# DRAM scratch of the stacked queries and keys laid out by stack row, in a transformer block chain on one core

### Which function is being tuned?

```python
q = (x @ Wq + bq).reshape(B, S, N_HEAD, HEAD_DIM).transpose(0, 2, 1, 3)
k = (x @ Wk + bk).reshape(B, S, N_HEAD, HEAD_DIM).transpose(0, 2, 1, 3)
v = (x @ Wv + bv).reshape(B, S, N_HEAD, HEAD_DIM).transpose(0, 2, 1, 3)
scores = jnp.einsum('bhqd,bhkd->bhqk', q / math.sqrt(HEAD_DIM), k)
scores = scores + attention_bias
scores = jnp.where(src_mask, -jnp.inf, scores.astype(jnp.float32))
probs = jax.nn.softmax(scores, axis=-1).astype(v.dtype)
ctx = jnp.einsum('bhqk,bhkd->bhqd', probs, v)
```

### Which lines change?

The scratch is laid out as [part, half of the heads, row in the strip of 32, pair of heads, position]. A row of a stack then lies in DRAM as 4 pairs x 256 positions x 4 bytes, 4 KB in one piece, and each read takes one such piece for a partition. Each of the writes is now four DMAs of 128 KB in pieces of 1 KB. In k_stack the head of the pair is the outer index, so the four pairs of a half lie side by side in a partition; the score matmul takes its 512 columns as two runs of 256. Semaphore counts follow, with those in the first batch and in ScalarE's waits changed in the same way.

```diff
@@ -811,6 +811,7 @@
     STACKED = 16 * 3 * TERMS
+    WRITTEN = 16 * 2 * DC
...
-        k_stack = sb("b_k_stack", [TERMS * STRIP, NH // 2, 2, S], F32R)
-        q_rows = nc.dram_tensor("q_rows", [P, 2, DC, S], F32, kind="Internal").ap()
-        k_rows = nc.dram_tensor("k_rows", [P, 2, DC, S], F32, kind="Internal").ap()
+        k_stack = sb("b_k_stack", [TERMS * STRIP, 2, NH // 2, S], F32R)
+        q_rows = nc.dram_tensor("q_rows", [2, DC, STRIP, IN_CHUNK, S], F32, kind="Internal").ap()
+        k_rows = nc.dram_tensor("k_rows", [2, DC, STRIP, IN_CHUNK, S], F32, kind="Internal").ap()
...
+            def write(rows_, part, done):
+
+                for h in range(2):
+                    for m in range(DC):
+                        sp.dma_start(rows_[h, m].rearrange("r n s -> n r s"),
+                                     part[:, h, m, :].bitcast(F32)).then_inc(done, 16)
+
             def write_keys(b):
                 wait_apart(sp, q["k_lo"], b + 1)
-                sp.dma_start(k_rows, k_part[:, :, :, :].bitcast(F32)).then_inc(k_out, 16)
+                write(k_rows, k_part, k_out)
 
             def write_queries(b):
                 wait_apart(sp, q["q_lo"], b + 1)
-                sp.dma_start(q_rows, q_part[:, :, :, :].bitcast(F32)).then_inc(q_out, 16)
+                write(q_rows, q_part, q_out)
 
             def stack_keys(m):
                 for term, part in enumerate(K_TERMS):
                     for j in range(2):
                         lo = STRIP * term + HD * j
-                        src = k_rows[:, part, m, :].rearrange("(n j d) s -> j d n s", j=2, d=HD)
-                        sp.dma_start(k_stack[lo:lo + HD, IN_CHUNK * m:IN_CHUNK * (m + 1), j, :].bitcast(F32),
-                                     src[j]).then_inc(stacked[m], 16)
+                        sp.dma_start(k_stack[lo:lo + HD, j, IN_CHUNK * m:IN_CHUNK * (m + 1), :].bitcast(F32),
+                                     k_rows[part, m, HD * j:HD * (j + 1)]).then_inc(stacked[m], 16)
 
             def stack_queries(m):
                 for term, part in enumerate(Q_TERMS):
-                    src = q_rows[:, part, m, :].rearrange("(n r) s -> r n s", r=STRIP)
                     lo = STRIP * term
                     sp.dma_start(q_stack[lo:lo + STRIP, IN_CHUNK * m:IN_CHUNK * (m + 1), :].bitcast(F32),
-                                 src).then_inc(stacked[m], 16)
+                                 q_rows[part, m]).then_inc(stacked[m], 16)
...
-                wait_apart(sp, k_out, 16 * b + 16)
+                wait_apart(sp, k_out, WRITTEN * b + WRITTEN)
                 stack_keys(0)
                 next_bias(1)
-                wait_apart(sp, q_out, 16 * b + 16)
+                wait_apart(sp, q_out, WRITTEN * b + WRITTEN)
                 stack_queries(0)
...
-                pe.matmul(ps[:, S_BANK + x % 4, :], q_stack[:, pair, c * P:(c + 1) * P],
-                          k_stack[:, pair, :, :].rearrange("p j s -> p (j s)"), start=True, stop=True).then_inc(score_mm, 1)
+                pe.matmul(ps[:, S_BANK + x % 4, :].rearrange("p (j s) -> p j s", j=2), q_stack[:, pair, c * P:(c + 1) * P],
+                          k_stack[:, :, pair, :], start=True, stop=True).then_inc(score_mm, 1)
```

More of the change, by code:

```diff
@@ L963, in _ @@
             write_queries(0)
-            sp.wait_ge(k_out, 16)
+            sp.wait_ge(k_out, WRITTEN)
             stack_keys(0)
-            sp.wait_ge(q_out, 16)
+            sp.wait_ge(q_out, WRITTEN)
             stack_queries(0)
@@ L1162, in q_high @@
                 if x > 0:
-                    act.wait_ge(q_out, 16 * (seq(i, x) - 1))
+                    act.wait_ge(q_out, WRITTEN * (seq(i, x) - 1))
                 for m in range(DC):
@@ L1171, in k_high @@
                 if x > 0:
-                    act.wait_ge(k_out, 16 * (seq(i, x) - 1))
+                    act.wait_ge(k_out, WRITTEN * (seq(i, x) - 1))
                 for m in range(DC):
```

### What does the profiler show before the change?

One profiled execution on the slowest core, in us unless ns is written; L12 is line 12 of the kernel. 1 busy time (PEld: TensorE's weight loads), 2 busy tenths in 40 slices (PEclk: granted clock), 3 DMA queues, 4 the chain that ended last, 5 costly groups with the idle time before them and its releaser, 6 DMA issues. The chain is left out here.

```text
span 941.3 us, 20923 instructions
## 1 busy us (share of the span) xinstructions
PE 793.2 (84%) x5813; PEld 667.0 (71%) x5814; DVE 642.8 (68%) x2184; ACT 600.6 (64%) x1282; POOL 593.4 (63%) x464
## 2 busy tenths in 40 slices
PE   3669878879737787998989889988988799999996
PEld 2658667667535566777667677766765699999996
DVE  4367998998726476888768778777876545555542
ACT  2036555556316586898868788887877556666662
POOL 1134665666576586878877787887872256666653
PEclk9589989899968899999989999999999799999999
DMA  8610111000049988999998999999980000000000
GB/s 280 192 34 21 39 46 42 25 24 24 13 156 268 270 229 254 273 275 273 286 263 249 260 278 267 273 272 278 267 251 2 1 23 22 23 22 22 22 17 28
DMA packets 125761, 137.99 MB, mean 147 GB/s; under 512 B 12748, under 2 KB 115060, under 8 KB 125588
## 3 DMA queue, kind: packets, MB, share of 16 engines
q1 hardware_dynamic: 123668, 133.26, 48.7%
q10 hardware_dynamic: 1728, 3.15, 1.0%
q0 software_dynamic: 320, 1.05, 0.3%
HBM read 112.48 MB, written 21.00 MB: 142 GB/s over the span
## 5 line engine op out<-in xcount | busy, mean ns | idle before, releaser
L1332 POOL TENSOR_TENSOR b_bias<-b_bias,b_mask_sum 128x1024 f32<-128x1024 f32 x128 | 302.0, 2381 | 92.5 <-DMA b_bias<-in_fside_Bx16xSxS 89.5
L1182 ACT ACTIVATE b_prob<-b_prob,b_lowest 128x256 f32<-128x256 f32 x512 | 223.1, 504 | 8.6 <-DVE b_lowest L1268 8.6
L1268 DVE CUSTOM_DVE_ANT_0 b_prob<-ps,b_bias 128x256 f32<-128x256 f32 x512 | 190.6, 420 | 11.9 <-PE ps L1087 6.1
L1100 PE MATMUL ps<-ident,b_prob 128*128 128x128 f32 x1024 | 162.6, 282 | 15.1 <-ACT b_prob L1182 9.5
L1100 PEld LDWEIGHTS ps<-ident,b_prob 128*128 128x128 f32 x1024 | 128.7, 145 | 46.7 <-issue 14.6
L1087 PE MATMUL ps<-b_k_stack,b_q_stack 96*128 96x512 f32 x256 | 122.7, 482 | 39.9 <-DMA b_q_stack<-q_rows 33.3
L1189 ACT ACTIVATE b_pT<-ps 128x512 f32<-128x512 f32 x160 | 95.4, 596 | 67.3 <-PE ps L1100 64.7
L1276 DVE COPY b_pT<-ps 128x512 f32<-128x512 f32 x96 | 66.0, 687 | 36.3 <-PE ps L1100 36.0
L1087 PEld LDWEIGHTS ps<-b_k_stack,b_q_stack 96*128 96x128 f32 x256 | 50.5, 198 | 45.4 <-issue 33.9
L379 PE MATMUL ps<-c_h_part,w_ff 128*128 128x256 f32 x256 | 74.2, 290 | 0.8 <-DVE c_h_part L1491 0.8
L381 PE MATMUL ps<-c_h_part,w_ff 128*128 128x256 f32 x256 | 73.4, 287 | 0.0
(11 more groups left out here) (201 smaller groups left out, 2066.7 us busy)
## 6 DMA issues: line engine op xcount, KB each, us to landing
b_bias<-in_fside_Bx16xSxS SPq DMA_DIRECT2D x64, 1024.0 KB, 7.8
b_k_stack<-k_rows SPq DMA_DIRECT2D x192, 64.0 KB, 3.1
b_q_stack<-q_rows SPq DMA_DIRECT2D x96, 128.0 KB, 5.9
k_rows<-b_k SPq DMA_DIRECT2D x16, 512.0 KB, 6.0
q_rows<-b_q SPq DMA_DIRECT2D x16, 512.0 KB, 3.5
x_lane<-in_x SPq DMA_DIRECT2D x16, 256.0 KB, 2.7
out<-c_rot SPq DMA_DIRECT2D x16, 256.0 KB, 2.1
b_x_rows<-x SPq DMA_DIRECT2D x15, 256.0 KB, 6.7
```

The lines of the kernel that those rows point to most:

```text
L1100: last = pe.transpose(ps[:, T_BANK + x % 2, j * P:(j + 1) * P], prob[:, x % NP_, j * P:(j + 1) * P], t["ident"][:, :])
L1182: act.activation(prob[:, r, j * S:(j + 1) * S], prob[:, r, j * S:(j + 1) * S], ACT.Exp, bias=lowest[:, r, j:j + 1], scale=-1.0).then_inc(e ...
L1268: dve.tensor_tensor_reduce(prob[:, r, j * S:(j + 1) * S], ps[:, S_BANK + x % 4, j * S:(j + 1) * S], bias[:, g, 2 * p + j, c, :], -1.0, 3.0 ...
L1332: pool.tensor_tensor(bias[:, g, :, c, :], bias[:, g, :, c, :], mask_sum[l][:, c:c + 1, :].to_broadcast([P, GH, S]), ALU.add).then_inc(bias ...
```

### How long did it take before?

| | |
|---|---|
| median of 3 runs | 944.07 us (943.11 to 945.72) |
| the profiled execution's own time | 943.05 us |
| its span | 941.3 us |
| mean granted TensorE clock | 0.94 of full speed |
| TensorE busy | 793.2 us (84%) |
| VectorE, ScalarE, GpSimd busy | 642.8, 600.6, 593.4 us |
| score matmuls, L1087 | x256, mean 482 ns |
| DMA packets | 125761, 137.99 MB |
| k_stack reads, each 64 KB | x192, median 3.1 us to landing |
| q_stack reads, each 128 KB | x96, median 5.9 us to landing |
| k_rows writes, each 512 KB | x16, median 6.0 us to landing |
| q_rows writes, each 512 KB | x16, median 3.5 us to landing |
| bias loads, each 1024 KB | x64, median 7.8 us to landing |

### What did the forecast say?

The prediction took TensorE's wait for q_stack, a chain on one DMA queue, as the path. Reads 0.8 us earlier, less 0.1 for writes and 0.35 for issues, over 15 batches save about 5 us: 939 us, range 926 to 951 us.

### Faster or slower?

The kernel now needs 10.8% more time.

The changed kernel takes 1044.27 us (median of 4 runs, 1043.21 to 1045.93), against 943.59 us for the kernel before beside it (942.27 to 945.72). The ratio is 1.1079, with a 95% interval of 1.1054 to 1.1104. The span of the profiled execution grows from 941.3 to 1041.5 us.

What follows compares the result with a forecast made beforehand.

Steps and rivals of the forecast that it cites:

- the score matmuls' wait for q_stack is the path: Attention stage: TensorE lost 32.3 us in 13 waits for q_stack (300 to 700 us), the path on which the change acts.
- the smaller pieces of the writes cost about 0.1 us: Scratch writes: 256 pieces of 4 KB become 1024 of 1 KB, queued behind 1 MB of bias; about 0.1 us lost.
- three more issues of 0.35 us would delay the key reads: DMA queue: key reads start about 0.7 us later in every second batch, 0.35 us on average.
- the other side of the prediction: Reads slow from landing in 16 or 32 partitions or from issues: no gain, about 952 us; slower by over 0.3%: 0.32.
- larger reads give more than the writes lose, about 5 us net: Stack reads and scratch writes: 0.8 - 0.1 - 0.35 = 0.35 us per batch over 15 batches, about 5 us.
- 0.8 us in 15 batches: Reads mixed with bias: 4 KB pieces recover most of 3.3 us against 2.3 us, an estimated 0.8 us earlier per batch.
- the score matmul reads two runs of keys at no cost: Score matmul: reading its keys in two runs of 256 columns was taken as free.
- The clock, which was left out of the sum: A shorter wait may also keep the clock up; not counted, no size given.

### Why was the prediction wrong?

The main cause: each write of the scratch ran on 4 of the 16 DMA engines. The change gives the DRAM side of a write the shape 4 pairs x 32 rows x 256, with the 4 outermost. In the changed kernel the writes ran at 96 GB/s with a DMA share of 0.27, and the packet records show four packets under way at a time. With 32 rows outermost the stretch of the writes, with bias beside them, showed 349 to 373 GB/s, a share of 1.05 to 1.10 and 17 packets at a time. With 32 rows outermost in the same writes, and nothing else changed, the kernel took 937.53 us in place of 1044.27 us. With a 4 x 32 DRAM side alone, put into the kernel before by one unused row behind each 32, it took 1051.26 us, beside 939.99 us without. The late writes held back the reads of the queries behind them, and TensorE's wait for q_stack grew by 71.5 us.

The Trainium skill states this rule in the page "DMA: Bandwidth & Descriptors", section "Why a DMA increments its semaphore by 16 and not by 1": the engine count is the largest number up to 16 that divides, on both sides, the size of the slowest dimension that isn't of size 1, and each engine that takes part adds one to the semaphore. The trace agrees: sides of 128 partitions and 4 pairs give 4, at a quarter of the share, and the packets under 512 B differ by 12 for each write between the forms with 4 and with 32 outermost. Dimensions that are neither 4 nor a multiple of 16 were not tried, so what the rule says of other divisors no run here shows.

Point by point:

- **That the score matmuls' wait for q_stack is the path: right.** TensorE's wait for it grew from 33.3 to 104.8 us. With the longer busy time at the lower clock (793.2 to 820.0 us), that is 98.3 of 100.2 us of span.
- **That the smaller pieces of the writes cost about 0.1 us: this is the step that failed.** The write was priced by its bytes and pieces, at the rate of all engines, and the order of its dimensions was not looked at. At 96 GB/s, on four engines, the 1 MB per batch needs 10.9 us; at 349 GB/s it would need 3.0 us. The reads of the queries were issued 11.5 us after the first write of q_rows in the batch that was followed. Later reads were slow too: a key read of 64 KB went from 3.1 to 6.4 us to landing, and took 3.6 us with 32 outermost in the writes, which reads as waiting behind the backlog of the four. The smaller pieces and the added issues, without the order of dimensions, cost a ratio of 1.0113, about 10 us.
- **That three more issues of 0.35 us would delay the key reads: right in kind, for pieces of 1 KB with 128 outermost.** The 7 to 11 us that the other side of the prediction gave for late issues and smaller writes hold the 10 us measured for the two together. The delay itself was misjudged, at 0.7 us in every second batch. Before, the key reads followed that closely, 0.66 to 0.72 us behind the first issue of q_rows, in three batches besides the first; with four writes in pieces of 1 KB they came 2.11 to 2.30 us behind it in these three, 1.4 to 1.6 us later. In the changed kernel the issues themselves were held back: in the batches followed, four writes of q_rows took 4.98 us to issue, against 1.75 us for four with 32 outermost.
- **That larger reads give more than the writes lose, about 5 us net: in line with the run in which all engines write.** The changed kernel with 32 rows outermost in its writes took 937.53 us against 939.99 us, and the ratio of 0.9923 (0.9883 to 0.9964) makes it some 7 us. That is near the forecast, but the terms are not confirmed one by one. The kernel before with writes in pieces of 1 KB took 950.45 us, so what else changed returned 13 us, where the prediction had 0.8 us in 15 batches, 12 us. The prediction's count of the pieces was half of what it should be: 768 of 1 KB that become 192 are those for one half of the heads, 384 KB of keys and 384 KB of queries, and a batch has 1536 that become 384. Its 0.8 us was worked out for one half. The order inside k_stack gives none of it (1.0024). The reads of 4 KB remain, and the grouping of the writes by pair; these two were not run apart, so the gain of the reads alone is argued and not shown.
- **That the score matmul reads two runs of keys at no cost: right.** It took 480 ns with that order alone, and the kernel 941.57 us beside 939.99 us (ratio 1.0024, 1.0002 to 1.0047).
- **The strongest way to the other side** named the landing partitions of the reads and the late issues, for 952 us. The mechanism that came was not among the ways considered: the time of 1044.27 us lies 93 us above the range of 926 to 951 us.
- **The clock, which was left out of the sum:** after 6.58 us of idle time TensorE ran at 0.50 of full speed in the next stretches, and its mean granted clock fell from 0.94 to 0.89. The same instructions were busy 26.8 us longer, and that is part of the loss.

### What carries over to other kernels?

Price a DMA by the outermost dimension of both of its sides before its bytes: where that was 4 here, the writes ran at about a quarter of the rate. A rearrangement on the DRAM side that puts a small dimension first can be undone by cutting the transfer along that small dimension. That leaves the larger one outermost; here the pieces and the number of issues stayed the same, and the time went from 1044.27 to 937.53 us. When a kernel that is held up by transfers shows a lower DMA share than before, look for a share near a simple fraction (0.27 of 1.07 here) and for the count of small packets, which tells the engines per transfer.

### What was not expected of the hardware?

- A DRAM side of 4 x 32 rows of 4 KB, with one row unused behind each 32, is written at 57 to 104 GB/s; the same partitions to 128 rows without gaps leave the kernel at 939.99 us in place of 1051.26 us. The gap of a row that nobody reads decides over four or sixteen engines: with it the 128 rows take two dimensions, 4 and 32, and without it one of 128.
- Issuing was slower with four engines: a write of 128 KB took 0.53 us (k_rows, median of 64) and 0.86 us (q_rows, median of 64) of SyncE's queue with 4 outermost, up to 1.68 us, and 0.43 and 0.44 us with 32 outermost, though all engines were busy then too.
- In pieces of 1 KB, with 16 engines in use each engine moved 22 to 23 GB/s (349 to 373 GB/s in all), with four 24 GB/s each. In these two runs the rate of one engine hardly depended on whether the others worked.
